# Encoder stage: next batch's norm and query/key projection placed between search passes, split on ScalarE and GpSimd, sparse scores placed within the feed-forward

## The edit

- A batch's first norm (statistics, application, copy of the transposed result) is done by VectorE between search passes 1, 3 and 5 of the batch before; TensorE does the transposes ahead of pass 4 and the query/key projections ahead of passes 8 and 10.
- The three-way split goes from VectorE to ScalarE (bias, casts) and GpSimd (subtractions), after the signs and the cuts.
- The sparse and value projections go, in eight steps through PS_TR, behind the kept tiles; ScalarE copies them out.
- The feed-forward uses PS_OUT and PS_TR in halves of 512 columns, and the eight sparse scores of the next batch go in between its matmuls on PS_WIDE.
- The last norm of a batch goes in five steps between maxima of the next batch's dense stage. The last batch does it as before. Batch 0's head stands ahead of the loop.
- `layernorm` is divided into `norm_stats` (statistics) and `norm_apply`; `affine` does one of its two operations per call; `mix_dense` moves behind search pass 0. QK_FULL and SPARSE_V get two buffers.

```diff
...
-        QK_FULL = sb("QK_FULL", [P, SEQ])
+        QK_FULL = [sb(f"QK_FULL{i}", [P, SEQ]) for i in range(2)]
...
-        SPARSE_V = sb("SPARSE_V", [P, TPB, SUMMED])
+        SPARSE_V = [sb(f"SPARSE_V{i}", [P, TPB, SUMMED]) for i in range(2)]
...
         def pool_keys(e, b):
+            if b >= 1:
+                e.wait_ge(S["ff_ps"], b)
...
+        def pool_split(e, b):
+            for i in range(2):
+                e.wait_ge(S["part0"], b * 2 + i + 1)
+                e.tensor_tensor(QK_REST[:, :], QK_FULL[i][:, :], QK_PARTS[:, i, 0, :], ALU.subtract).then_inc(S["rest"], 1)
+                e.wait_ge(S["part1"], b * 2 + i + 1)
+                e.tensor_tensor(QK_PARTS[:, i, 2, :], QK_REST[:, :], QK_PARTS[:, i, 1, :], ALU.subtract)
+                e.drain().then_inc(S["split"], 1)
...
+                if k == 1 and b + 1 < BATCH:
+                    pool_rstd(e, b + 1, 0)
...
+            pool_rstd(e, 0, 0)
+            pool_split(e, 0)
             for b in range(BATCH):
-                pool_rstd(e, b, 0)
                 pool_keys(e, b)
+                if b >= 1:
+                    pool_rstd(e, b - 1, 2)
                 pool_cuts(e, b)
-                for k in (1, 2):
-                    pool_rstd(e, b, k)
+                if b + 1 < BATCH:
+                    pool_split(e, b + 1)
+                pool_rstd(e, b, 1)
+            pool_rstd(e, BATCH - 1, 2)
...
+        def norm_transposes(e, b):
+            e.wait_ge(S["xn"], b + 1)
+            for t in range(TPB):
+                x = e.transpose(PS_WIDE[0][:, P * t:P * t + P], X_NORM[:, t, :], IDENT[:, :])
+            x.then_inc(S["xT_ps"], 1)
+        def qk_project(e, b, i):
+            e.wait_ge(S["xT_ready"], b + 1)
+            if i == 1 and b >= 1:
+                e.wait_ge(S["mixed"], b)
+            for c in range(2):
+                x = e.matmul(PS_WIDE[i][:, 512 * c:512 * c + 512], WQK[:, i, :], X_NORM_T[:, 512 * c:512 * c + 512],
+                             start=True, stop=True)
+            x.then_inc(S["q_ps"], 1)
+        def aux_project(e, b, n):
+            if n >= 1:
+                e.wait_ge(S["aux_ready"], b * AUX + n)
+            if n < 4:
+                w, c = (WQS, WKS)[n // 2], n % 2
+                x = e.matmul(PS_TR[0:RANK, :], w[:, :], X_NORM_T[:, 512 * c:512 * c + 512], start=True, stop=True)
+            else:
+                for j in range(2):
+                    t = 2 * (n - 4) + j
...
+            x.then_inc(S["aux_ps"], 1)
+        def sparse_score(e, b, t):
+            if t >= 2:
+                e.wait_ge(S["e_ready"], b * TPB + t - 1)
+            elif t == 0:
+                e.wait_ge(S["aux_ready"], b * AUX + 4)
+                e.wait_ge(S["qk_full"], 2 * b + 2)
+            for c in range(2):
+                x = e.matmul(PS_WIDE[t % 2][:, 512 * c:512 * c + 512], SPARSE_Q[:, P * t:P * t + P],
+                             SPARSE_K[:, 512 * c:512 * c + 512], start=True, stop=True)
+            x.then_inc(S["ss_ps"], 1)
         def pe_counts(e, b):
             for k in range(PASSES):
+                if b + 1 < BATCH:
+                    if k == 4:
+                        norm_transposes(e, b + 1)
+                    if k in (8, 10):
+                        qk_project(e, b + 1, (k - 8) // 2)
...
+            norm_transposes(e, 0)
+            for i in range(2):
+                qk_project(e, 0, i)
+            for n in range(AUX):
+                aux_project(e, 0, n)
+            for t in range(TPB):
+                sparse_score(e, 0, t)
             for b in range(BATCH):
...
+                more = b + 1 < BATCH
...
+                        if t < 2:
+                            if more:
+                                e.wait_ge(S["qk_full"], 2 * (b + 1) + t + 1)
+                            elif t == 1:
+                                e.wait_ge(S["mixed"], b + 1)
...
+                    if more and t < TPB:
+                        aux_project(e, b + 1, t)
                 e.wait_ge(S["x1"], b + 1)
+                if more:
+                    e.wait_ge(S["aux_ready"], (b + 2) * AUX)
+                banks = (PS_OUT, PS_TR)
                 for t in range(TPB):
-                    x = e.transpose(PS_WIDE[0][:, P * t:P * t + P], NORM_OUT[:, t, :], IDENT[:, :])
-                x.then_inc(S["x1T_ps"], 1)
-                e.wait_ge(S["x1T_ready"], b + 1)
+                    x = e.transpose(banks[t // 4][:, P * (t % 4):P * (t % 4) + P], NORM_OUT[:, t, :], IDENT[:, :])
+                    if t % 4 == 3:
+                        x.then_inc(S["x1T_ps"], 1)
+                if more:
+                    sparse_score(e, b + 1, 0)
+                    sparse_score(e, b + 1, 1)
                 for j in range(4):
-                    if j >= 2:
-                        e.wait_ge(S["h_ready"], b * 4 + j - 1)
                     for c in range(2):
-                        x = e.matmul(PS_WIDE[j % 2][:, 512 * c:512 * c + 512], WF1[:, P * j:P * j + P],
-                                     NORM_OUT_T[:, 512 * c:512 * c + 512], start=True, stop=True)
-                    x.then_inc(S["h_ps"], 1)
-                e.wait_ge(S["h_ready"], b * 4 + 4)
+                        if j == 0:
+                            e.wait_ge(S["x1T_ready"], b * 2 + 2)
+                        else:
+                            e.wait_ge(S["h_ready"], 2 * (b * 4 + j - 1) + c + 1)
...
+                    if more and j >= 1:
+                        sparse_score(e, b + 1, j + 1)
+                e.wait_ge(S["h_ready"], (b + 1) * 8)
                 for t in range(TPB):
+                    if more and t == 4:
+                        sparse_score(e, b + 1, 5)
                     o = PS_MAX[t // 4][:, P * (t % 4):P * (t % 4) + P]
                     for j in range(4):
                         e.matmul(o, HIDDEN_T[:, j, P * t:P * t + P], WF2[:, j, :], start=(j == 0), stop=False)
                     x = e.matmul(o, ONES_ROW[:, :], ROWS[:, 3 * P:4 * P], start=False, stop=True)
                 x.then_inc(S["ff_ps"], 1)
+                if more:
+                    sparse_score(e, b + 1, 6)
+                    sparse_score(e, b + 1, 7)
...
+            def qk_full(b):
+                for i in range(2):
+                    e.wait_ge(S["q_ps"], b * 2 + i + 1)
+                    e.activation(QK_FULL[i][:, :], PS_WIDE[i][:, :], ACT.Identity, bias=COLS[:, i:i + 1]).then_inc(S["qk_full"], 1)
+                e.drain()
+                for i in range(2):
+                    e.activation(QK_PARTS[:, i, 0, :], QK_FULL[i][:, :], ACT.Copy).then_inc(S["part0"], 1)
+            def second_part(b, i):
+                e.wait_ge(S["rest"], b * 2 + i + 1)
+                e.activation(QK_PARTS[:, i, 1, :], QK_REST[:, :], ACT.Copy).then_inc(S["part1"], 1)
+            def aux_copy(b, n):
+                e.wait_ge(S["aux_ps"], b * AUX + n + 1)
+                if n < 4:
+                    i, c = n // 2, n % 2
+                    e.activation((SPARSE_Q, SPARSE_K)[i][:, 512 * c:512 * c + 512], PS_TR[0:RANK, :], ACT.Identity,
+                                 bias=COLS[0:RANK, 2 + i:3 + i]).then_inc(S["aux_ready"], 1)
+                else:
+                    ts = slice(2 * (n - 4), 2 * (n - 4) + 2)
+                    v = PS_TR[:, :].rearrange("p (t x) -> p t x", t=2)
+                    e.activation(V_DENSE[:, ts, :, :].rearrange("p t h d -> p t (h d)"), v[:, :, 0:P], ACT.Copy)
+                    e.activation(SPARSE_V[b % 2][:, ts, 0:P], v[:, :, P:2 * P], ACT.Copy)
+                    e.drain().then_inc(S["aux_ready"], 1)
...
+            qk_full(0)
+            second_part(0, 0)
+            for n in range(AUX):
+                if n == 2:
+                    second_part(0, 1)
+                aux_copy(0, n)
+            for t in range(TPB):
+                sparse_exp(0, t)
...
+                if more:
+                    qk_full(b + 1)
+                    second_part(b + 1, 0)
...
+                    if more:
+                        aux_copy(b + 1, t)
+                        if t == 0:
+                            second_part(b + 1, 1)
+                banks = (PS_OUT, PS_TR)
+                for c in range(2):
+                    e.wait_ge(S["x1T_ps"], b * 2 + c + 1)
+                    e.activation(NORM_OUT_T[:, 512 * c:512 * c + 512], banks[c][:, :], ACT.Copy).then_inc(S["x1T_ready"], 1)
                 for j in range(4):
...
+                between(k)
...
+            def last_norm(b, step):
+                if step == 0:
+                    norm_stats(mixed)
+                elif step == 1:
+                    norm_apply(mixed, norm_out, 2, b)
+                    e.drain()
+                elif step in (2, 3):
+                    affine(step)
+                    e.drain()
+                else:
+                    xb = X[:, b * TPB:(b + 1) * TPB, :]
+                    e.tensor_tensor(xb, xb, NORM_OUT[:, :, :], ALU.add)
...
+                    if b >= 1 and v in (21, 25, 29, 33, 37):
```

(114 more changed lines are left out.)

51 lines of the change are left out of this document (10 added, 41 removed).

## What the kernel has to compute

```python
qkv = src @ in_proj_w.T + in_proj_b             # 16 heads of width 8
attn = softmax(q @ k.T / sqrt(dh)); dense_output = (attn @ v) @ out_proj_w.T + out_proj_b
Q, K, V = src @ Qp_w.T + Qp_b, src @ Kp_w.T + Kp_b, src @ Vp_w.T + Vp_b     # rank 64, 64, 128
aw = softmax(Q @ K.T / sqrt(64))
topv, topi = top_k(aw, int(s * 0.2))            # 204 of 1024 kept per row
sparse_output = normalized(kept(aw)) @ V
fused = sig * dense_output + (1.0 - sig) * sparse_output
x = layernorm(src + fused)
ff = relu(x @ ff1_w.T + ff1_b) @ ff2_w.T + ff2_b                            # width 512
return layernorm(x + ff)
# around it: x = x + encoder(layernorm(x))
```

## Where the time went without the edit

| | us |
|---|---|
| Median of 3 runs | 6660.79 |
| Lowest, highest | 6642.75, 6661.42 |
| The profiled execution's own time | 6617.36 |
| Its span | 6614.6 |
| Mean granted TensorE clock | 0.903 |

### Profiler output for the unedited kernel

How to read it: one execution, slowest core, us unless ns; L and a number is a source line. 1 busy time by engine, 2 the same in 40 slices (tenths; PEclk the granted TensorE clock), 3 DMA queues, 4 the chain that set the end, 5 groups by cost and what they waited for, 6 DMA issues and landing times.

```text
span 6614.6 us, 191105 instructions
## 1 busy us (share of the span) xinstructions
PE 5148.7 (78%) x76690; PEld 3438.1 (52%) x76885; DVE 5147.0 (78%) x8424; ACT 3466.0 (52%) x5388; POOL 2411.6 (36%) x2366
## 2 busy tenths in 40 slices
PE   6856875786587558888888888888888888888887
PEld 2244134224413436666666666666666666666665
DVE  5676768566676868888888888888888888888888
ACT  3571464257146425555555555555555555555555
POOL 1050013004001334444444444444444444444444
PEclk8897798689779889999999999999999999999999
DMA  1000000000000022222222222222222222222223
GB/s 41 10 2 17 10 4 1 20 10 1 15 10 6 1 56 58 58 55 71 56 53 57 65 61 57 56 65 63 53 57 59 68 58 55 55 73 52 57 58 80
DMA packets 261734, 281.45 MB, mean 43 GB/s; under 512 B 132171, under 2 KB 147493, under 8 KB 259878
## 3 DMA queue, kind: packets, MB, share of 16 engines
q1 hardware_dynamic: 260902, 269.26, 15.9%
HBM read 36.93 MB, written 8.39 MB: 7 GB/s over the span
## 4 chain that ended last, share of the span: by engine, by line
PE 24%; DVE 14%; issue 11%; POOL 9%; DVEq 4%; ACT 2%; POOLq 1%; DMA 0%; SPq 0%; ACTq 0%
PE b_PS_QK L901 6%; POOL b_TURN_COS L1367 3%; POOL b_INV_NORM L1360 3%; PE b_PS_TR L998 3%; DVE b_ATT_OUT L1260 2%; DVE b_TURN_COS L1200 2%; PE b_PS_MIX L1032 2%; PE b_PS_ATT L931 2%; POOL b_RSTD L1373 2%; PE b_PS_ATT L970 2%; DVE b_SQUARE_SUM L1187 2%; PE b_PS_MIX L1019 2%; PE b_PS_MIX L946 2%; DVEq L1258 2%; DVE b_ROW_SUM L1248 2%
## 5 line engine op out<-in xcount | busy, mean ns | idle before, releaser
L1360 POOL TENSOR_TENSOR b_INV_NORM<-b_SQUARE_SUM,b_NHALF 128x16 f32<-128x16 f32 x391 | 1148.1, 2936 | 57.5
L901 PE MATMUL b_PS_QK<-b_Wqkv,b_TILE_T 128*128 128x512 f32 x1564 | 825.6, 651 | 129.0 <-DVE b_TURN_COS L1200 105.2
L628 DVE TENSOR_REDUCE a_MAX_HALF<-a_PS_MAX 128x1 f32<-128x512 f32 x1024 | 642.9, 684 | 246.2 <-PE a_PS_MAX L288 227.6
L498 ACT ACTIVATE a_PROBS_T<-a_PS_WIDE 128x1024 f32<-128x1024 f32 x512 | 513.0, 1025 | 549.9 <-PE a_PS_WIDE L310 546.9
L1358 POOL TENSOR_SCALAR b_SQUARE_SUM<-b_SQUARE_SUM 128x16 f32<-128x16 f32 x391 | 98.9, 253 | 1856.2 <-DVE b_SQUARE_SUM L1187 1856.2
L1121 ACT ACTIVATE b_PROBS<-b_SHIFTED 128x1024 f32<-128x1024 f32 x194 | 205.0, 1057 | 849.0 <-DVE b_SHIFTED L1238 849.0
L288 PE MATMUL a_PS_MAX<-a_K_PACK,a_Q_PACK 64*128 64x512 bf16 x1024 | 430.4, 442 | 181.2 <-DVE a_MAX_HALF L628 164.7
L1092 ACT ACTIVATE b_SQUARES<-b_PS_QK 128x1024 f32<-128x1024 f32 x391 | 401.7, 1027 | 258.3 <-PE b_PS_QK L901 258.3
L1187 DVE TENSOR_REDUCE b_SQUARE_SUM<-b_SQUARES 128x16 f32<-128x1024 f32 x391 | 466.0, 1192 | 90.5 <-ACT b_SQUARES L1092 90.3
L1210 DVE TENSOR_TENSOR b_TURN_SIN<-b_PS_QK,b_ROPE 128x512 f32<-128x512 f32 x782 | 499.6, 680 | 0.7
L271 PE MATMUL a_PS_MAX<-a_PROBS_T,a_IDENT_BF 128*128 128x128 bf16 x5120 | 317.5, 223 | 233.5 <-DVE a_PROBS_T L547 233.5
(11 more groups left out here) (204 smaller groups left out, 11353.6 us busy)
## 6 DMA issues: line engine op xcount, KB each, us to landing
b_V_WINDOWS<-b_V_ROWS SPq DMA_DIRECT2D x1170, 128.0 KB
b_V_WINDOWS<-b_V_ROWS SPq DMA_DIRECT2D x780, 64.0 KB
b_Wqkv<-wqkv_dram SPq DMA_DIRECT2D x7, 1024.0 KB, 5.1
b_SHIFTED_IN<-b_H SPq DMA_DIRECT2D x197, 32.0 KB
b_SHIFTED_IN<-b_H SPq DMA_DIRECT2D x197, 31.8 KB
b_MID<-b_MID SPq DMA_DIRECT2D x194, 31.8 KB
parts_dram<-a_QK_PARTS SPq DMA_DIRECT2D x24, 256.0 KB, 2.5
a_Q_PACK<-parts_dram SPq DMA_DIRECT2D x384, 16.0 KB
```

The source lines that it names most:

```text
L498: e.activation(PROBS_T[:, u % 8, :], PS_WIDE[u % 2][:, :], ACT.Exp, scale=AD ** -0.5).then_inc(S["exp"], 1)
L628: e.tensor_reduce(MAX_HALF[:, a, qt, h:h + 1], PS_MAX[h][:, :], AX.X, ALU.max).then_inc(S["mx_red"], 1)
L901: x = e.matmul(PS_QK[:, 512 * j:512 * j + 512], TILE_T[s][:, :], Wqkv[:, col:col + 512], start=True, stop=True)
L1360: e.tensor_tensor(INV_NORM[:, i, :], SQUARE_SUM[:, i, :], NHALF[:, :], ALU.pow).then_inc(S["rn_ready"], 1)
```

## Timing with the edit

Run time went down by 0.82%.

The changed kernel took 6600.3 us (median of 20 runs), the kernel before 6661.7 us (median of 20): ratio 0.9918, 95% interval 0.9905 to 0.9932, about 61 us. The prediction said 6588 us, within 6545 to 6635. On another chip the gain came out smaller: 38 us (ratio 0.9960, told at the end of the experiments).

A forecast was written before the change was run, and what follows sets the result against it. Boundary scores were taken to follow TensorE's matmuls and hand-overs, not VectorE. Net 28 us per boundary, 84 in all, with 14 charged to batch 0: 6661 − 84 + 14 = 6591, set at 6588 us, range 6545 to 6635.

The forecast's parts named there:

- Boundary, saved 46 us each: Batch boundary: norms, projections and split leave a 90.5 us stretch; 44 us remain, feed-forward 22.6 plus woven scores.
- the 20 to 22 estimated: Boundary: woven sparse scores add 20 to 22 us, not 27, as exp and maxima partly hide behind feed-forward matmuls.
- Search, 9 us given back per batch: Search: next norm and a copy cost some 6 us, three TensorE insertions some 3, per batch.
- the 6 us for VectorE's part: Search: the next norm and a copy on VectorE, which mostly sets the search, cost some 6 us.
- the 3 us for TensorE's: Search: three TensorE insertions cost some 3 us.
- Dense stage, 6 us given back per batch: Dense stage: the 10.5 us last norm moves in; mutual waits of VectorE and TensorE hide only part, leaving 6.
- Kept tiles, 3 us: Kept tiles: they get the auxiliary projections, at 3 us per batch.
- Batch 0, 14 us: Batch 0's head: nothing to overlap; one-bank auxiliary projections and four GpSimd subtractions ahead of ScalarE's copies cost 14 us.
- The sum: Whole kernel: 46 saved, 18 given back, net 28 us per boundary, 84 in all, less 14 for batch 0.
- The way to the other side: Whole kernel: 65 us boundary, all 25 us of insertions paid, batch 0 loses 20: 6680 us; slower had chance 0.03.

## Afterwards

### Why the prediction was right, and where two of its terms were wrong

The main cause of the gain: each batch's head (first norm, projections, split, sparse scores) and last norm left the boundary, the stretch from one batch's middle norm to the next batch's first dense maximum, where no dense or search work ran. It now takes 50 us instead of 99.6, three times, so about 149 us less. With the whole head put back behind the feed-forward, its sparse scores included, the stretch took 101 to 105 us and the kernel 1.0071 times the kernel before, against 0.9918 as changed. Of the 149 us some 82 are given back inside the encoder (searches, kept tiles, dense stages, the head of batch 0), and the profiles show the untouched local-attention stack some 29 us longer; that leaves 39 us between the means of the profiled executions. The medians are 61 us apart in the first comparison (20 runs each) and 38 on a third chip, so the size of the gain is known only to lie between some 40 and 60 us.

Point by point:

- *Boundary, saved 46 us each.* Measured 49.8. The prediction left 44 us behind the end of the middle norm, and 40.6 remained. TensorE is the busiest engine of the stretch, as it said (39 of 50 us), and the woven scores did cost less than their old cadence of 3.4 us each: 18 us for the eight, against the 20 to 22 estimated. But the reason given, exponentials and maxima hidden behind the feed-forward's matmuls, is the smaller part. With the scores placed behind the feed-forward instead, the stretch took 58 us, and 5.7 of these 8 us are TensorE's same instructions at a lower clock (busy 44.8 instead of 39.2 us, mean granted clock 0.70 instead of 0.79). The larger part of the saving, some 42 us, comes from the head and the last norm not being there.
- *Search, 9 us given back per batch.* This is the term that was mis-sized: 165.2 us on average over three profiles against 148.5 over two before, so 16.7. The inserts' own time is 6.3 us over passes 1 to 6; the 6 us for VectorE's part were right, the 3 us for TensorE's hardly show. Two costs were not seen. The first is the clock: TensorE waits 2.8 to 4.3 us for VectorE's inserts, the granted clock falls to 0.5 (1.2 GHz) behind such waits, and a pass's counts take 4.05 us instead of 2.41. With unread matmuls in the waits the clock stayed at 1.00 and six passes took 30.2 us instead of 36.7 on average. About 2 us of this belong to the mix of the dense output, which the change moved behind pass 0: where it stands there without a next norm, the six passes took 25.5 to 28.3 us, before 23.9. The second is GpSimd: its subtractions of 2.1 us hold VectorE up (five compares took 3.94 us beside one instead of 2.07), which costs the end of a search about 4 us. Starting the subtractions later moved this loss into the kept tiles and saved nothing. Inserts 6.3, clock 6.5 and subtractions 4 come to 17 us, against the 16.7 measured.
- *Dense stage, 6 us given back per batch.* Wrong the other way. With the last norm taken out of the dense stages of batches 1 to 3 they were no shorter (285, 281 and 273 us, against 275 to 285 with it in, both a mean of 280). VectorE is idle for about 90 us in a dense stage, which has room for all of it. Put back at the boundary it cost 16 us, not its 10.5, since GpSimd's copies of the keys then run beside it.
- *Kept tiles, 3 us.* Measured 2.9 (67.3 against 64.4).
- *Batch 0, 14 us.* Measured 16 (70.4 against 54.8). The reason given, a split and one-bank projections with nothing to stand beside, fits; no run takes it apart.
- *The sum.* 28 us net per boundary predicted, 49.8 − 16.7 − 2.9 = 30.2 measured. That it came out so close is luck in part: the search's missing 8 us and the dense stage's surplus 6 us nearly cancel. Over the encoder the prediction had 84 − 14 = 70 us less, the profiles have 68. The stack's 29 us stand against that, and the prediction had nothing for them. The profiled executions are only two and three, and single executions vary by up to 45 us (the kernel before ran between 6628 and 6673 us), so their means can't be held to the medians' 61.
- *The way to the other side*, a slower kernel, asked for 65 us behind the end of the middle norm, all 25 us of the given-back time, and 20 us in batch 0. Behind the middle norm 40.6 us remained, 19.6 were given back, and batch 0 lost 16.

What stays open is why the stack is longer. Its instructions and its granted clock (0.94 to 0.95) are the same. Over 4000 us of it, TensorE's idle time in front of the attention scores that waits for nothing the profile shows is 190 us in both profiles of the kernel before and 222, 226 and 232 in the three of the changed one; but with the head put back it was 192 as well, at a stack of 4286 us. The queue that brings instructions in moved 176 packets in both profiles of the kernel before and 242 in all eight of changed kernels, which goes with the longer stack but does not show that it causes it. Two profiles of one kernel and eight of its relatives say that the difference is there, and not what makes it.

### What to carry to other kernels

Move work off a stretch where most engines idle and nothing overlaps, and price the move on both sides. What leaves the boundary counts whole (149 us here). What is inserted elsewhere is free only where the host engine has idle time enough, and it costs more than its own time if TensorE's wait grows and its clock falls. An insert into the dense stage, where VectorE was busy 179 of 271 us, cost nothing that showed; one into the search, which VectorE paced, cost 6 us of its own and 6 to 7 of clock. Work that goes from VectorE to GpSimd isn't off VectorE if it runs beside VectorE's compares or scans in SBUF: each subtraction of 2.1 us took 1.8 us of them back.

### What the hardware showed that was not expected

- VectorE's compares, a scan and a shift beside a GpSimd subtraction last 1.8 us longer whatever their size: 0.17 to 1.95 us for 8 columns, 2.29 to 4.05 for a scan of 1024. Reductions of PSUM tiles kept their length: a count beside a subtraction took 0.56 us, and the sparse maxima beside GpSimd's copies of the keys 1.23 (654.29 us), as elsewhere.
- More work made TensorE's share of the search shorter: 65 extra matmuls a batch raised the clock of passes 1 to 6 from 0.73 to 1.00.
- The order of the same matmuls changed their speed: with the scores woven into the feed-forward TensorE was busy 39.2 us in a boundary, with the scores behind it 44.9, at clocks of 0.79 and 0.69.
- Two executions of the same kernel differ by up to 16 us in one dense stage (270 and 287 us), at mean granted clocks of 0.84 and 0.79.
